# The opening of a cross attention: another PSUM bank for half of the keys, and a new order of the fill-in work

### What does this kernel compute?

```python
qp = q @ Wq.T                                   # q: 8 x 256 x 512, Wq: 512 x 512
kv = latent_kv @ Wkv_expand.T                   # latent_kv: 8 x 256 x 128, Wkv_expand: 1024 x 128
k, v = jnp.split(kv, 2, axis=-1)
...
scores = jnp.einsum('bhqd,bhkd->bhqk', qh, kh) * inv_sqrt_d
scores = jnp.where(causal, scores, jnp.finfo(scores.dtype).min)
attn = jax.nn.softmax(scores, axis=-1)
out = jnp.einsum('bhqk,bhkd->bhqd', attn, vh)
out = out.transpose(0, 2, 1, 3).reshape(b, sq, H)
return out @ Wout.T
...
x = _layernorm(x + _L0_xattn_ref(x, ctx_512, L0_xattn_Wq, L0_xattn_Wkv_expand, L0_xattn_Wout), axis=-1)
```

### What was edited?

The second half of the opening's keys (batch 2) is projected into bank 0 in place of bank 1; the keys' first half moves from behind head 3 to behind head 4, the query units from behind heads 5, 7, 2 and 4 to behind 5, 6, 3 and 5. The second peaks of batch 0 are turned right behind the opening and their load waits for the first exponent matmul; the two values of batch 1 move from the second half of step 0 to behind its heads 1 and 3. ScalarE and VectorE follow, and no other step changes.

```diff
--- before.py
+++ after.py
@@ -601,6 +601,7 @@
         normed_stored = sem("normed_stored")
 
 
+        VALUES_AT = (1, 3)
         FIRST_T, END_T = -1, B + 1
         NORMED = B - GB
 
@@ -650,6 +651,9 @@
 
         def order(b, u, i):
             return HEADS * b + UH * u + i
+
+        def key_bank(b, u):
+            return ps_pj[:, 0 if b == GB else u]
 
         block = ctx.enter_context(nc.Block())
 
@@ -680,6 +684,8 @@
 
             def load_peaks(b, u):
                 sp.wait_ge(m_lo_done, 2 * b + u + 1)
+                if b == 0 and u == 1:
+                    sp.wait_ge(e_ready, 1)
                 for r, m in ((K_ROWS, m_hi), (K_ROWS + 1, m_lo)):
                     sp.dma_start(sq[b % 2][r:r + 1, u].bitcast(F32), m[:, u].bitcast(F32)).then_inc(m_loaded, 16)
 
@@ -818,7 +824,7 @@
                 act.wait_ge(xkq_ready, k_count(b, u))
                 if b > GB:
                     act.wait_ge(split_stored, split_count(b - 1, u))
-                act.activation(split[:, u, KH].rearrange("p c t -> p (c t)"), ps_pj[:, u], ACT.Copy).then_inc(xkq_hi_done, 1)
+                act.activation(split[:, u, KH].rearrange("p c t -> p (c t)"), key_bank(b, u), ACT.Copy).then_inc(xkq_hi_done, 1)
 
             def queries(b, u):
                 act.wait_ge(xkq_ready, q_count(b, u))
@@ -861,11 +867,13 @@
                             keys(b, 1)
                         if i == 4:
                             queries(b, 1)
-                    if real(t + 1):
+                    if t and real(t + 1):
                         if i == 5:
                             values(t + 1, 0)
                         if i == 6:
                             values(t + 1, 1)
+                if t == 0 and u == 0 and i in VALUES_AT:
+                    values(1, VALUES_AT.index(i))
 
             def keep(b):
                 act.wait_ge(rinv_lo_done, inverse_count(b))
@@ -896,6 +904,7 @@
             peaks(0, 0)
             keys(GB, 1)
             queries(GB, 1)
+            peaks(0, 1)
             act.wait_ge(consts, 12)
             act.activation(spread[:], spread_from.rearrange("p c h m -> p c (h m)"), ACT.Copy).then_inc(r_hi_o_kept, 1)
             for t in range(B):
@@ -903,7 +912,7 @@
                     for i in range(UH):
                         exponent(t, u, i)
                         fill(t, u, i)
-                        if i == 4 and u == 0:
+                        if i == 4 and u == 0 and t:
                             peaks(t, 1)
                         if i == 1 and u == 1 and real(t + 1):
                             peaks(t + 1, 0)
@@ -929,7 +938,7 @@
 
             def keys(b, u):
                 dve.wait_ge(xkq_hi_done, k_count(b, u))
-                dve.tensor_tensor(split[:, u, KL].rearrange("p c t -> p (c t)"), ps_pj[:, u],
+                dve.tensor_tensor(split[:, u, KL].rearrange("p c t -> p (c t)"), key_bank(b, u),
                                   split[:, u, KH].rearrange("p c t -> p (c t)").bitcast(F32), ALU.subtract)\
                     .then_inc(xkq_lo_done, 1)
 
@@ -1018,7 +1027,7 @@
                 if i == 2:
                     turned(GB, 0)
                     turned(GB, 1)
-                if i == 3:
+                if i == 4:
                     keys(GB, 0)
             for i in range(UH):
                 maxima(0, 1, i)
@@ -1026,9 +1035,11 @@
                     queries(GB, 0)
                 if i == 1:
                     peaks(0, 0)
+                if i == 2:
                     keys(GB, 1)
-                if i == 5:
+                if i == 6:
                     queries(GB, 1)
+            peaks(0, 1)
             for t in range(B):
                 for u in range(2):
                     for i in range(UH):
@@ -1037,7 +1048,7 @@
                         fill(t, u, i)
                         if t >= 1 and u == 0 and i in (1, 2):
                             normalize(t - 1, i - 1)
-                        if u == 0 and i == 5:
+                        if u == 0 and i == 5 and t:
                             peaks(t, 1)
                         if u == 1 and i == 2 and real(t + 1):
                             peaks(t + 1, 0)
@@ -1078,10 +1089,10 @@
                     pe.wait_ge(c_lo_done, b - GB + 1)
                     pe.wait_ge(xkq_lo_done, x_count(b, 0))
                 else:
-                    pe.wait_ge(xkq_lo_done, q_count(b, 0))
+                    pe.wait_ge(xkq_lo_done, k_count(b, 0) if b == GB else q_count(b, 0))
                 for c in range(UC):
                     cols = slice((UC * u + c) * P, (UC * u + c + 1) * P)
-                    mm = three_pass(pe, ps_pj[:, u, c * S:(c + 1) * S], wkv_hi[:, 0, cols], wkv_lo[:, 0, cols],
+                    mm = three_pass(pe, key_bank(b, u)[:, c * S:(c + 1) * S], wkv_hi[:, 0, cols], wkv_lo[:, 0, cols],
                                     c_hi[:, b % 2], c_lo[:, b % 2], True, True)
                 mm.then_inc(xkq_ready, 1)
 
@@ -1089,7 +1100,7 @@
                 if c == 0:
                     pe.wait_ge(xkq_lo_done, x_count(b, 1))
                 if c == UC:
-                    pe.wait_ge(xkq_lo_done, k_count(b, 1))
+                    pe.wait_ge(xkq_lo_done, q_count(b, 0) if b == GB else k_count(b, 1))
                 cols = slice(c * P, (c + 1) * P)
                 for j in range(DC):
                     mm = three_pass(pe, ps_pj[:, 1, c % UC * S:(c % UC + 1) * S], wq_hi[:, j, cols], wq_lo[:, j, cols],
@@ -1101,7 +1112,7 @@
                 t = b - 1
                 p = projected(t)
                 if t == 0:
-                    pe.wait_ge(xkq_lo_done, q_count(GB, 1) if k else k_count(GB, 0))
+                    pe.wait_ge(xkq_lo_done, q_count(GB, 1) if k else k_count(GB, 1))
                 elif t >= 1 and k == 0:
                     pe.wait_ge(out_added, 2 * t)
                 elif t >= 1:
@@ -1228,8 +1239,10 @@
                             query(b, i - 1)
                     if real(o) and i in (1, 2):
                         out(o, 1, i - 1)
-                    if real(t + 1) and i in (5, 6):
+                    if t and real(t + 1) and i in (5, 6):
                         value(t + 1, i - 5)
+                if t == 0 and u == 0 and i in VALUES_AT:
+                    value(1, VALUES_AT.index(i))
 
             for i in range(UH):
                 scores(0, 0, i)
@@ -1238,17 +1251,18 @@
                 if i == 2:
                     turn(GB, 0)
                     turn(GB, 1)
-                if i == 3:
+                if i == 4:
                     keys(GB, 0)
-                if i in (5, 7):
-                    query(GB, (i - 5) // 2)
+                if i in (5, 6):
+                    query(GB, i - 5)
             for i in range(UH):
                 scores(0, 1, i)
                 if i == 0:
                     peaks(0, 0)
                     keys(GB, 1)
-                if i in (2, 4):
-                    query(GB, UC + (i - 2) // 2)
+                if i in (3, 5):
+                    query(GB, UC + (i - 3) // 2)
+            peaks(0, 1)
             for t in range(B):
                 for u in range(2):
                     for i in range(UH):
@@ -1257,7 +1271,7 @@
                         below_peak(t, u, i)
                         if t >= 1 and u == 0 and i == 1:
                             spread_out(t - 1)
-                        if u == 0 and i == 4:
+                        if u == 0 and i == 4 and t:
                             peaks(t, 1)
                         if u == 1 and i == 1 and real(t + 1):
                             peaks(t + 1, 0)
```

### Where does the old version spend its time?

How to read it: one execution, slowest core, us unless ns; L and a number is a source line. 1 busy time by engine, 2 the same in 40 slices (tenths; PEclk the granted TensorE clock), 3 DMA queues, 4 the chain that set the end, 5 groups by cost and what they waited for, 6 DMA issues and landing times. The chain is left out here.

```text
span 1079.8 us, 18113 instructions
## 1 busy us (share of the span) xinstructions
PE 1018.6 (94%) x6368; PEld 861.0 (80%) x6368; DVE 665.3 (62%) x1509; ACT 458.3 (42%) x805; POOL 273.1 (25%) x367
## 2 busy tenths in 40 slices
PE   7899999999989999999877979999999999999997
PEld 5688888888778888887655759899998999778785
DVE  4836556377265767777353856776777775253576
ACT  5623414146226444544434315565665664221110
POOL 4510100213043233333343221222121220503040
PEclk9999999999977999999988989999999999899999
DMA  5503032023777788786413057888878773615042
GB/s 163 189 1 117 0 108 96 0 78 116 208 199 197 194 230 229 208 224 168 176 46 126 19 174 262 248 262 262 267 252 282 254 245 114 221 33 191 4 156 78
DMA packets 87183, 172.66 MB, mean 160 GB/s; under 512 B 8112, under 2 KB 36016, under 8 KB 85328
## 3 DMA queue, kind: packets, MB, share of 16 engines
q1 hardware_dynamic: 81008, 150.08, 44.9%
q0 software_dynamic: 6112, 21.76, 6.2%
HBM read 130.92 MB, written 37.49 MB: 156 GB/s over the span
## 5 line engine op out<-in xcount | busy, mean ns | idle before, releaser
L45 PE MATMUL a_ps_proj<-region_a_rounded,arena 128*128 128x512 f32 x272 | 107.4, 395 | 10.8 <-DVE region_a_rounded L369 6.2
L45 PE MATMUL e_ps_h<-e_x_lo,e_gu_hi 128*128 128x256 f32 (+1 forms) x384 | 111.4, 290 | 3.7 <-DVE e_x_lo L2145 3.0
L953 DVE CUSTOM_DVE_ANT_0 b_dump<-b_ps_s,b_mask 128x128 f32<-128x128 f32 (+1 forms) x256 | 80.3, 353 | 47.3 <-PE b_ps_s L1143 44.2
L46 PE MATMUL e_ps_h<-e_x_hi,e_gu_lo 128*128 128x256 f32 (+1 forms) x384 | 108.3, 282 | 0.0
L47 PE MATMUL e_ps_h<-e_x_hi,e_gu_hi 128*128 128x256 f32 (+1 forms) x384 | 108.2, 282 | 0.0
L46 PE MATMUL a_ps_proj<-region_a_rounded,arena 128*128 128x512 f32 x272 | 106.4, 391 | 0.0
L47 PE MATMUL a_ps_proj<-region_a_rounded,arena 128*128 128x512 f32 x272 | 106.3, 391 | 0.0
L388 DVE SCALAR_TENSOR_TENSOR f_region_b<-a_ps_proj,a_taps,f_region_b 128x510 f32<-128x510 f32 (+2 forms) x96 | 71.7, 746 | 43.9 <-ACT f_region_b L328 41.7
L2151 DVE TENSOR_TENSOR e_gu_lo<-f_region_a,e_gu_hi 128x704 fp32r<-128x704 f32 x92 | 81.4, 887 | 16.2 <-ACT e_gu_hi L2057 15.3
L843 ACT ACTIVATE b_pt<-b_ps_x 128x384 f32<-128x384 f32 x128 | 61.8, 487 | 61.4 <-PE b_ps_x L1167 61.0
L757 POOL TENSOR_SCALAR_AFFINE_SELECT b_pt<-b_pt 128x256 f32<-128x256 f32 x128 | 51.8, 407 | 123.4 <-ACT b_pt L843 123.1
(11 more groups left out here) (400 smaller groups left out, 2699.6 us busy)
## 6 DMA issues: line engine op xcount, KB each, us to landing
f_region_a<-we_gate_up SPq DMA_DIRECT2D x88, 352.0 KB, 6.1
qk_split<-arena SPq DMA_DIRECT2D x24, 512.0 KB, 5.6
y_slots<-f_region_b SPq DMA_DIRECT2D x16, 512.0 KB, 3.4
f_x_next<-x SPq DMA_DIRECT2D x7, 1024.0 KB, 5.8
b_sk<-qk_split SPq DMA_DIRECT2D x24, 256.0 KB, 4.1
b_sq<-qk_split SPq DMA_DIRECT2D x24, 256.0 KB, 5.8
f_region_a<-we_down SPq DMA_DIRECT2D x12, 512.0 KB, 6.9
f_region_b<-we_down SPq DMA_DIRECT2D x11, 512.0 KB
```

The lines of the kernel that those rows point to most:

```text
L45: pe.matmul(out, a_hi, b_lo, start=first, stop=False)
L46: pe.matmul(out, a_lo, b_hi, start=False, stop=False)
L953: ins = dve.tensor_tensor_reduce(dump[:, n % 2, cols], ps_s[:, n % 2, cols], mask[:, cols], -1.0, 3e38, ALU.add, ALU.min, peak[:, u, k, i: ...
```

### What were the times without the change?

| | |
|---|---|
| median of 3 runs | 1081.48 us |
| the profiled execution, its own time | 1081.56 us |
| its span | 1079.8 us |
| TensorE busy | 1018.6 us, 94% of the span |
| VectorE busy | 665.3 us, 62% |
| ScalarE busy | 458.3 us, 42% |
| cross attention's matmuls, first score to last output projection | from 293.1 us to 549.5 us |
| the opening, first score of batch 0 to first score of batch 1 | from 293.1 us to 316.0 us |
| load of the inputs of batch 4, issue to landing, median | 10.4 us |

### What was expected?

The bound was a chain from TensorE's projections over ScalarE's and VectorE's copies back to the projection bank, beside TensorE's clock. Terms 4.5 + 1 + about 1 gave 6.5 us off 1081.5: 1075.0 us, range 1069.0 to 1080.5.

### What happened to the run time?

The edit hardly moved the run time (-0.42%).

| | before | changed |
|---|---|---|
| median time | 1081.52 us (22 runs) | 1076.80 us (22 runs) |
| ratio to the kernel before, 95% interval | | 0.9958, 0.9941 to 0.9976 |
| ratio in a later comparison of the same two | | 0.9943, 0.9917 to 0.9969 |
| the profiled execution, its time and span | 1081.56, 1079.8 us | 1073.96, 1072.1 us |

By the ratio the changed kernel is faster by 0.42%, with an interval of 0.24% to 0.59%; the medians are 4.7 us apart (the ratio is not the quotient of the medians, so the two differ a little). The later comparison, with 10 and 23 runs, gave 0.57%. One of the 22 executions before took 3015.48 us, which hardly moves a median. The profiled execution of the changed kernel is one of its quicker ones, 2.8 us under its median, while that of the kernel before lies at its median.

A forecast was written before the change was run, and what follows sets the result against it.

The forecast's parts named there:

- the two waits on the shared bank: Batch 0's second half of scores, before the keys' second half and the third query unit: 3.0 us of waits would go.
- the clock, once held: Two late query units, at 0.41 us a matmul against 0.28 before the waits: 2 us more if the clock holds.
- 0.5 us would be given back to VectorE's maxima: Opening: the first keys now stand behind a head that VectorE must free, giving back 0.5 us.
- the first peaks' load: Start of the exponent phase: queued behind inputs issued at 300.9 that need 10.4 us, it forbids starting much before 311.5.
- the early load of the second peaks: Ninth head of the exponent phase: asked for at the opening's end, it lands in time, ending a 0.92 us wait.
- the two value units of batch 1: Exponent phase: the values only move and take the same time on TensorE.
- the clock would rise earlier in the exponent phase: A stretch with an earlier clock rise gives about 1 us; the whole exponent phase keeping its clock, 4 us more.
- later work is a chain which shifts: After the changed stretch: all later work is a chain on TensorE and shifts with it.
- A gain over 0.5%: Whole kernel: faster by over 0.5%, chance 0.56; within 0.38, slower 0.06.
- The slower way: Opening's new end: idleness keeps the clock at half through both query units into batch 1, near 1087 us; slower chance 0.06.
- The strongest rival: Filled-waits forecast, opening and step 0: the clock is the larger gain, total 4 to 6 us under before; no chance given.

### Why was the prediction right?

The main cause of the measured gain is the other PSUM bank for the keys' second half. Alone, with the old order of all else, it shortened the stretch from the first score of batch 0 to the first score of batch 2 from 48.48 to 43.72 us, and the kernel to 0.996 of its time (0.9939 to 0.9981); the new order with the old bank left the stretch at 47.47 us and the kernel at 0.9988 (0.9963 to 1.0014), which is no measurable gain. In what follows the opening ends with the first score of batch 1, and step 0 (the heads with their exponents, then the weighted sums of batch 0) with the first score of batch 2; the first peaks are the row maxima of batch 0's first eight heads, the second peaks those of the other eight; the units are the projections that stand between the heads as fill-in work. The steps of the prediction, one by one:

- That the two waits on the shared bank, 1.23 and 1.78 us, would go. Right: with the bank alone both units start without one.
- That the clock, once held, would give 2 us more in the late query units. Right: with the waits left in place but filled with matmuls nobody reads, the opening fell by 2.33 us. The bank's 4.94 us in the opening (22.96 to 18.02) are, to within 0.04, 3.01 of waits and 2.33 of clock, less 0.36 for a new wait on the maxima. It isn't sure in every execution: in a second profile of the changed kernel the clock fell once in the opening, which took 1.10 us longer. The Trainium skill, page "TensorE: Matmul & The Clock Gate", Part 1, gives the clock two states, half and full; the traces agree, as the query matmuls of 256 columns start every 0.12 us in some stretches and every 0.21 us in others, and windows of 1 us show 0.50 or 1.00 wherever the clock doesn't change inside them.
- That 0.5 us would be given back to VectorE's maxima, so that the exponent phase would begin near 311.5. Mis-sized. The new waits were 0.61 and 0.62 us, and 1.77 us before the second peaks' transpose, where 0.62 and 0.75 had stood; 1.6 us in all, less 0.23 of a shorter wait earlier on. The opening shrank by 4.05 us where 4.5 were forecast; the phase began at 312.7, of which 0.7 is a later start of the whole cross attention. VectorE must finish the last head's maxima before these peaks can be turned, and this term was missing from the sum: with the second peaks put back the opening was 1.23 us shorter.
- That the first peaks' load would not let the phase begin much sooner. Right as a bound: with the second peaks back, TensorE came earlier and waited 0.96 us for that load, issued at 305.46, until 311.84. In the changed kernel itself it was not the bound.
- That the early load of the second peaks would take away the ninth head's wait of 0.92 us, for a gain of 1 us. Half of the step held: the wait went, but the opening paid for it. The net was 0.46 us in the traces, less than two profiles of one kernel differ by (1.08 us), so no gain is shown.
- That the two value units of batch 1 (projections, moved from the second half of step 0 to behind its second and fourth head) would only move, at the same time on TensorE, and that the clock would rise earlier in the exponent phase, for about 1 us. Wrong in its way: the clock didn't rise earlier, it stayed at full until past the ninth head, and then was at half in the sums. With the values moved back it fell early in step 0. The heads gained 3.65 us by the early values and the sums lost 2.61, so 1.04 was left: the size that was forecast, by another way, which is luck, and no more than two profiles of one kernel differ by. Nor is the gain in the heads all clock. In the kernel with the old bank, new order, early peaks and early values, the heads ran at 0.50 and still took 1.51 us less than with the values late (16.88 against 18.39), because at the low clock the early heads otherwise went at 1.15 us each, with VectorE busy nearly all the time, and TensorE alone needs 0.85. The 1.2 us a head that the prediction names is thus an average over the phase (19.52 us for 16 heads with their fill-in work), and not TensorE's time for one. In the second profile of the changed kernel the clock had fallen once in the opening, and the stretch was no shorter than with the values late.
- That later work is a chain which shifts. The traces allow it, no more: 738.3 us remain after the stretch before and 736.7 after, but the range over all eight profiles, of seven kernels with the same code from there on, is 732.8 to 743.9 us.

The sum came near in part by luck: the opening gave less than forecast (4.05 and, in the second profile, 2.95 us for 4.5), and step 0 more (2.79 and 2.81 us for 2). The forecast was 6.5 us and the medians moved by 4.7; the two profiles of the changed kernel save 6.8 and 5.8 us in the stretch, that is 0.63% and 0.53% of the kernel, of which the first lies just outside the measured 0.24% to 0.59%. A gain over 0.5% was given a chance of 0.56; the first comparison, with 0.42%, missed it narrowly, the later one gave 0.57%, and both intervals hold 0.5%. The slower way, an idle spell at the end of the opening that keeps the clock at half into batch 1, half happened: the idle spell of 1.77 us is there, but the clock held through the first half of step 0, and batch 1 ran at full.

The strongest rival, that the gain was the clock's alone and the waits counted for nothing, falls: with the waits filled the clock's part was 2.3 of 4.9 us in the opening, it changed nothing in step 0, and the kernel's time was no shorter by any measurable amount (1.0002). Which part of the last 2.1 us (43.72 to 41.64) belongs to the order, the peaks and the values stays open: the totals can't tell, and the traces give 1.06 for order and peaks and 1.02 for values, from one profile each, while the changed kernel's own two profiles differ by 1.08.

### What carries over to other kernels?

When a projection waits for its own bank to be copied out and subtracted, look first whether another bank is already free at that moment: one changed bank index, with the waits that follow from it, removed two waits, and the clock that fell behind them came back too. The Trainium skill, page "PSUM — Partial Sum Buffer", section "PSUM bank collisions raise a hardware error", says to guard PSUM with semaphores by bank and quadrant, not by address. No run here tests a finer guard: the keys' half fills its whole bank, so it must wait for the bank's data in any case. The two waits were 3.0 us together. Where VectorE sets the pace of the heads, TensorE has time for fill-in work: with the value units there, the heads took 16.88 us in place of 18.39 at nearly the same low clock. See which engine the heads wait for before placing such work. Before work is moved ahead of a phase, count what it must itself wait for there: the second peaks moved out of one wait of 0.92 us and into 1.23 us of longer opening.

### What did the runs show of the hardware that was not expected?

- The clock fell after short waits between busy stretches. In the kernel before it was 1.00 from 305 to 306 us, with TensorE busy, and 0.62 from 306 to 307, inside the wait of 1.78 us; ahead of that stood the wait of 1.23 us and then 1.4 us of work. With both waits filled it stayed at 1.00.
- The same program, with the same waits of 0.61 and 0.62 us, kept 1.00 from 304 to 310 us in one profile and was granted 0.72 in another, and the opening took 1.1 us longer.
- Once at half, the clock stayed there for the whole of step 0 in the kernel before, although TensorE's matmuls were busy 5.99 of the 6 us from 328 to 334; it came back only in the sums. With six matmuls of 512 columns (the two value units) behind the second and the fourth head of step 0 it stayed at full for some 10 to 13 us of that step in three profiles; in a fourth, where it had been at half from 307 to 313 us, it didn't. In the four profiles without them it was at half within about 2 us of the start of step 0.
- Work that the change doesn't touch varies by 11 us between profiles. In the kernel with the filled waits, one step between the sums of two batches (426.46 to 460.81 us) took 34.4 us where the same step took 30.2 to 31.3 in the others: the clock was 0.88 and 0.95 in two stretches of 10 us, and TensorE waited 1.20 us for a peaks' load and 1.72 us at another head. So a gain of 5 us needs many runs to be seen, while a trace shows where a wait has gone.
